# All stages' loops written out, their openings rearranged, and the mask of the first attention moved between engines

## What was changed

The loops of all six stages are written out in Python, so that no stage has a loop, and what a loop counted in registers (addresses, values waited for) is a constant. In the first attention GpSimd adds the mask in all units but those of the first head's first half (28 of 32 in a group), and TensorE adds it in 4. Of the openings, four things change: the first batch's mask is loaded at the end of `front`, into memory held over both stages; in both feed-forwards the low parts of the first pieces of W1 and W2, made on VectorE before the first rows are normalized until now, are made after it, W1's before the first inner product and W2's behind it, with separate waits; Wo of the first feed-forward is placed so that the second layer's key weights can take its memory when it is done; and these key weights are then loaded and split within that feed-forward's last block, beside the query weights, and no longer in `project`.

```diff
@@ -195,11 +195,14 @@
             self.psum = self.ctx.enter_context(nc.psum_tensor("psum", [P, 8, 512], F32))
-            with ExitStack() as memory:
-                self.front(memory)
-            self.end_stage()
-            with ExitStack() as memory:
-                self.biased_attention(memory)
+            with ExitStack() as masks:
+                self.mask_u8 = masks.enter_context(nc.sbuf_tensor("mask_u8", [P, KT, S], U8))
+                self.mask_in = self.kept_sem("mask_in")
+                with ExitStack() as memory:
+                    self.front(memory)
+                self.end_stage()
+                with ExitStack() as memory:
+                    self.biased_attention(memory)
             with ExitStack() as both:
@@ -220,14 +223,13 @@
         RING, WEIGHTS = 8, 4
-        SUMMED = HG - 1
         sb = lambda name, shape, dt=F32: memory.enter_context(nc.sbuf_tensor(f"{name}0", shape, dt))
 ...
         bias = sb("bias", [P, RING, S])
-        mask_u8 = sb("mask_u8", [P, KT, S], U8)
+        mask_u8, mask_in = self.mask_u8, self.mask_in
         mask = sb("mask", [P, KT, S], BF16)
@@ -246,7 +248,7 @@
         bias_in = [sem(f"bias_in{i}") for i in range(RING)]
-        mask_in, mask_made = sem("mask_in"), sem("mask_made")
+        mask_made = sem("mask_made")
         summed = sem("summed")
@@ -260,9 +262,9 @@
-        by_pool = lambda u: place(u)[1] >= HG - SUMMED
-
-        sums_before = lambda it, u: it * 8 * SUMMED + sum(by_pool(x) for x in range(u))
+        by_pool = lambda u: place(u)[1] > 0 or place(u)[2] == 1
+
+        sums_before = lambda it, u: it * sum(by_pool(x) for x in range(U)) + sum(by_pool(x) for x in range(u))
@@ -278,7 +280,7 @@
                     body(eng, 0, g, g == 0, False)
-                with eng.Fori(1, B - 1) as r:
+                for r in range(1, B - 1):
                     for g in range(G):
@@ -349,7 +351,6 @@
                 load_k(0, 0, 0)
-                load_mask(0)
                 for u in range(RING):
@@ -691,7 +692,7 @@
                     body(eng, 0, g, g == 0, False)
-                with eng.Fori(1, RUNS - 1) as r:
+                for r in range(1, RUNS - 1):
                     for g in range(RUN):
@@ -982,7 +983,7 @@
         for name in "qkv":
-            w[name] = head.wq if head and name == "q" else self.split_tensor(memory, f"w{name}{layer}", [P, DC, D])
+            w[name] = {"q": head.wq, "k": head.wk}[name] if head and name != "v" else self.split_tensor(memory, f"w{name}{layer}", [P, DC, D])
         qk_bias = head.qk_bias if head else sb("qk_bias", [P, 2 * DC])
@@ -1185,7 +1186,7 @@
                 iteration(eng, 1, 0, 1, lambda k: project(eng, 0, 0, 0, k))
-                with eng.Fori(1, B - 1) as i:
+                for i in range(1, B - 1):
                     body(eng, i)
@@ -1238,6 +1239,8 @@
                 def final(sp, project):
+                    sp.dma_start(self.mask_u8[:, :, :].bitcast(I32), ins["mask"][0].rearrange("(t p) k -> p t k", p=P)
+                                 ).then_inc(self.mask_in, DMA)
                     store_rows(NB - 1, BPS - 1)
@@ -1720,6 +1723,9 @@
         head = Head()
+        with ExitStack() as place:
+            head.wo = self.split_tensor(place, "ff_wo_of_first", [P, DC, D])
+        head.wk = self.split_tensor(memory, "project_wk", [P, DC, D])
         head.rows = rows = sb("ff_project_rows", [P, 2, TT, D])
@@ -1745,12 +1751,13 @@
         def start(ff_weights):
-            chunks = ins["L3_Wq"].rearrange("(c p) n -> p c n", p=P)
+            chunks = lambda name: ins[name].rearrange("(c p) n -> p c n", p=P)
             head.weights = Weights(self, [[
-                (chunks[:, c:c + 1, :], *(part[:, c:c + 1, :] for part in head.wq), 1 / math.sqrt(DH)) for c in range(DC)]])
+                (chunks(name)[:, c:c + 1, :], *(part[:, c:c + 1, :] for part in w), scale) for c in range(DC)]
+                for name, w, scale in (("L3_Wq", head.wq, 1 / math.sqrt(DH)), ("L3_Wk", head.wk, 1.0))])
             head.constants_in, head.constants_all = self.constants_by(4)
-        def sp(sp, f, free, stored):
+        def sp(sp, f, free, stored, wo_free):
             if f != 1:
@@ -1758,6 +1765,8 @@
                          ).then_inc(head.rows_in[0], DMA)
+            sp.wait_ge(*wo_free)
+            head.weights.load(sp, 1)
             for dst, src in ((gamma[:, :], ins["L3_gamma1"]), (beta[:, :], ins["L3_beta1"]),
@@ -1771,8 +1780,8 @@
         def act(act, f, banks):
-            if 3 <= f < 3 + DC:
-                head.weights.high_part(act, 0, f - 3)
+            if 3 <= f < 3 + 2 * DC:
+                head.weights.high_part(act, *divmod(f - 3, DC))
             if f == 9:
@@ -1796,8 +1805,8 @@
             chain = Chain(dve, head.vec, max(0, min(2 * (f - 4), 2 * TT)))
-            if 4 <= f < 4 + DC:
-                head.weights.low_part(dve, 0, f - 4)
+            if 4 <= f < 4 + 2 * DC:
+                head.weights.low_part(dve, *divmod(f - 4, DC))
             if 4 <= f < 4 + TT:
@@ -1832,8 +1841,8 @@
         proj = self.projection(memory, 1, head=head)
-        weights = Weights(self, proj.weight_groups("L3_", "kv"))
-        proj.until = lambda which: weights.until(which - 1) if which else head.weights.until(0)
+        weights = Weights(self, proj.weight_groups("L3_", "v"))
+        proj.until = lambda which: weights.until(0) if which == 2 else head.weights.until(which)
         rows, gamma, beta, affine = head.rows, head.gamma, head.beta, head.affine
@@ -1845,15 +1854,14 @@
-                for g in range(2):
-                    splits(g)
+                splits(0)
 ...
                 body(eng, 0)
-                with eng.Fori(1, B - 1) as i:
+                for i in range(1, B - 1):
                     body(eng, i)
@@ -1971,8 +1979,9 @@
         sem = lambda name: self.sem(f"ff_{name}{layer}")
-        wo, w1, w2 = (self.split_tensor(memory, f"ff_{name}{layer}", shape) for name, shape in
-                      (("wo", [P, DC, D]), ("w1", [P, DC, F]), ("w2", [P, FC, D])))
+        wo = head.wo if head else self.split_tensor(memory, f"ff_wo{layer}", [P, DC, D])
+        w1, w2 = (self.split_tensor(memory, f"ff_{name}{layer}", shape) for name, shape in
+                  (("w1", [P, DC, F]), ("w2", [P, FC, D])))
         chunks = lambda name: ins[pre + name].rearrange("(c p) n -> p c n", p=P)
@@ -2025,7 +2034,8 @@
-            def schedule(eng, ahead, step, end=lambda *a: None, splits=lambda g: None, next_stage=lambda f: None):
+            def schedule(eng, ahead, step, end=lambda *a: None, splits=lambda g: None, next_stage=lambda f: None,
+                         inner_weights=lambda: None, outer_weights=lambda: None):
@@ -2049,10 +2059,12 @@
                         splits(1)
+                inner_weights()
                 ahead(eng, 0, 0, 0, AFTER)
+                outer_weights()
                 for half in range(BPS):
                     body(eng, 0, half, False)
-                with eng.Fori(1, B - 1) as i:
+                for i in range(1, B - 1):
                     for half in range(BPS):
@@ -2096,7 +2108,7 @@
                 schedule(sp, ahead, lambda *a: None, end, next_stage=lambda f: head.sp(
-                    sp, f, (turned, DC * NB), (stored, DMA * TT * (NB - 1))))
+                    sp, f, (turned, DC * NB), (stored, DMA * TT * (NB - 1)), (out_done, TT * NB)))
                 sp.wait_ge(stored, DMA * TT * NB)
@@ -2106,7 +2118,7 @@
                     if isinstance(n, int) and n == 0 and f % 4 == 0:
-                        pe.wait_ge(weights.split, weights.until(1 + f // 4))
+                        pe.wait_ge(weights.split, weights.until(1 + f // 4) - 1)
                     at = slice(P * f, P * (f + 1))
@@ -2115,6 +2127,8 @@
                     pe.wait_ge(act_low, n * FC + f + 1)
+                    if isinstance(n, int) and n == 0 and f % 4 == 0:
+                        pe.wait_ge(weights.split, weights.until(1 + f // 4))
                     for t in range(TT):
@@ -2323,7 +2337,9 @@
-                schedule(dve, ahead, step, end, splits=lambda g: weights.low_parts(dve, g),
+                schedule(dve, ahead, step, end, splits=lambda g: weights.low_parts(dve, g) if g != 1 else None,
+                         inner_weights=lambda: weights.low_part(dve, 1, 0),
+                         outer_weights=lambda: weights.low_part(dve, 1, 1),
                          next_stage=lambda f: head.dve(dve, f))
```

## The computation

```python
x = adapter_then_layernorm(x, domain_id)          # 512 -> 128 -> expert -> 512
x = rotate(x, theta, phi)
# layer 1
x = ln(x) * (1 + scale) + shift                   # from the time step
q, k, v = heads(x @ Wq + bq), heads(x @ Wk + bk), heads(x @ Wv + bv)
scores = einsum('bhqd,bhkd->bhqk', q / sqrt(32), k) + attention_bias
scores = where(src_mask, -inf, scores)
ctx = softmax(scores) @ v
x = x + (ctx @ Wo + bo)
x = x + gelu2((ln(x) * g2 + beta2) @ W1 + b1) @ W2 + b2
# layer 2: causal attention, the same shape of feed-forward (exact gelu), then
x = x + gate * (layer2(x) - x)
```

## Baseline

| what | value |
|---|---|
| median of three runs | 4223.99 us |
| profiled execution, its own time | 4226.46 us |
| its span | 4224.3 us |
| TensorE busy | 3979.9 us (94%) |
| VectorE, ScalarE, GpSimd busy | 2582.1, 2077.5, 1339.7 us |
| 600 to 800 us (first attention): PE, DVE, ACT, POOL busy | 200.00, 177.26, 169.97, 171.87 us |
| 600 to 1400 us: units of the first attention (exponentials of ScalarE) | 380 |
| 600 to 800 us: DMA engines' busy share, granted clock | 0.95, 1.00 |
| 1500 to 1600 us (opening of the first feed-forward): PE busy, clock | 67.64 us, 0.81 |
| 2350 to 2400 us (opening of the projection): PE busy, clock | 43.00 us, 0.97 |
| 3400 to 3500 us (opening of the second feed-forward): PE busy, clock | 84.84 us, 0.87 |
| last products of the first attention / first of the next stage start | 1522.58 / 1537.34 us |

### Profiler output for the unedited kernel

The page is one execution under the profiler, slowest core; times in us unless marked ns, Lnnn a source line. Parts: engine busy times, 40 slices in busy tenths (PEclk is TensorE's granted clock), DMA queues, the critical chain, the costliest instruction groups (busy, mean ns, idle before and its releaser), DMA issues. The chain is left out here.

```text
span 4224.3 us, 78005 instructions
## 1 busy us (share of the span) xinstructions
PE 3979.9 (94%) x25320; PEld 3037.7 (72%) x25320; DVE 2582.1 (61%) x4885; ACT 2077.5 (49%) x3789; POOL 1339.7 (32%) x1073
## 2 busy tenths in 40 slices
PE   5999899999999969999999999898999879999999
PEld 3777566666666648888888788666666568888887
DVE  8996788888888854333333333588888753333332
ACT  4342788887888842111111233598888731111121
POOL 2110788888798732222222100000000011111111
PEclk8999899999999989999999999999999989999999
DMA  6877999999999950001000388633333230000000
GB/s 222 292 275 276 364 337 329 336 335 310 342 329 337 318 187 30 30 31 33 30 30 33 125 295 299 228 111 138 109 131 120 85 116 30 31 30 31 30 30 20
DMA packets 388104, 714.90 MB, mean 169 GB/s; under 512 B 32116, under 2 KB 184692, under 8 KB 387720
## 3 DMA queue, kind: packets, MB, share of 16 engines
q1 hardware_dynamic: 385944, 708.32, 47.6%
q10 hardware_dynamic: 1776, 1.84, 0.1%
HBM read 517.07 MB, written 192.98 MB: 168 GB/s over the span
## 5 line engine op out<-in xcount | busy, mean ns | idle before, releaser
L2252 DVE TENSOR_TENSOR ff_act_l<-ff_act_full,ff_act_h 128x512 fp32r<-128x512 f32 x256 | 219.9, 859 | 997.5 <-POOL ff_act_h L2220 997.5
L559 POOL TENSOR_TENSOR bias<-bias,mask 128x1024 f32<-128x1024 f32 x384 | 812.8, 2153 | 6.5 <-DMA bias<-bias 4.2
L2186 ACT ACTIVATE ff_act_full<-psum,ff_b 128x512 f32<-128x512 f32 x256 | 176.6, 690 | 1252.3 <-PE psum L92 1252.3
L452 DVE CUSTOM_DVE_ANT_0 shifted<-psum,bias 128x1024 f32<-128x1024 f32 x512 | 620.6, 1212 | 58.5 <-PE psum L384 47.0
L506 ACT ACTIVATE weights<-shifted,least 128x1024 f32<-128x1024 f32 x512 | 589.9, 1152 | 87.5 <-DVE least L452 80.0
L394 PE MATMUL psum<-ident,weights 128*128 128x128 f32 x4096 | 557.5, 279 | 7.9 <-ACT weights L506 4.3
L394 PEld LDWEIGHTS psum<-ident,weights 128*128 128x128 f32 x4096 | 445.3, 141 | 162.3 <-issue 132.2
L2220 POOL TENSOR_SCALAR ff_act_h<-ff_act_full 128x512 fp32r<-128x512 f32 x256 | 162.5, 635 | 1250.7 <-ACT ff_act_full L2186 1250.7
L898 ACT ACTIVATE weights<-shifted,least 128x896 f32<-128x896 f32 (+7 forms) x512 | 395.5, 773 | 88.8 <-DVE least L840 78.2
L461 DVE COPY turned<-psum 128x512 f32<-128x512 f32 x512 | 352.8, 689 | 101.1 <-PE psum L394 101.1
L840 DVE CUSTOM_DVE_ANT_0 shifted<-psum,ahead 128x896 f32<-128x896 f32 (+7 forms) x512 | 378.6, 748 | 50.4 <-PE psum L766 36.1
(11 more groups left out here) (281 smaller groups left out, 7344.2 us busy)
## 6 DMA issues: line engine op xcount, KB each, us to landing
bias<-bias SPq DMA_DIRECT2D x512, 512.0 KB, 5.8
k_stack<-k_stack_rows SPq DMA_DIRECT2D x128, 512.0 KB, 6.6
q_stack_rows<-out_h SPq DMA_DIRECT2D x128, 256.0 KB, 2.5
q_stack_rows<-out_l SPq DMA_DIRECT2D x128, 256.0 KB, 2.6
k_stack_rows<-out_h SPq DMA_DIRECT2D x128, 256.0 KB, 2.7
k_stack_rows<-out_l SPq DMA_DIRECT2D x128, 256.0 KB, 2.8
q_pair<-q_stack_rows SPq DMA_DIRECT2D x64, 512.0 KB, 6.3
q_stack<-q_stack_rows SPq DMA_DIRECT2D x64, 512.0 KB, 5.3
```

The costliest lines, as they stand in the source:

```text
L452: dve.tensor_tensor_reduce(out=shifted[:, u % 2, :], in0=psum[:, bank:bank + 2, :].rearrange("p b n -> p (b n)"), in1=bias[:, u % RING, :] ...
L559: pool.tensor_tensor(bias[:, u % RING, :], bias[:, u % RING, :], mask[:, tile, :], ALU.add).then_inc(summed, 1)
```

## Measured

Change in run time: -1.0%.

The changed kernel takes 4181.39 us (median of 4 runs, 4176.19 to 4182.91) where the kernel before takes 4224.17: a ratio of 0.9896, with a 95% interval of 0.9883 to 0.9908, or 42.8 us less. The profiled execution has a span of 4178.4 us.

A forecast was written before the change was run, and what follows sets the result against it. The prediction took TensorE to bound the first attention, the limit passing to GpSimd nearly at once. Gains of 8 + 9 + 10 + 18 + 4 = 49 us gave 4,175 us, range 4,140 to 4,212.

The forecast's parts named there:

- The loops: All stages: written-out loops remove branches and register work at loop edges, 18 us in all, 9.5 of them in the second attention.
- The estimate for the other stages: Stages other than the second attention: written-out loops save by estimate as much again as its 9.5 us of issue waits.
- The forecast's other reason, work in registers: Loop edges in all stages: written-out loops take away register work as well as branches, within the 18 us for loops.
- The share of the mask: First attention: the limit passes from TensorE to GpSimd nearly at once, leaving 0 to 20 us of gain, taken as 8.
- its sum of work: First attention: with 448 adds for 384, at 2153 ns each, and its other rows, GpSimd has about 1,062 us of work.
- The first mask loaded early: First attention's opening: the first batch's mask is already on chip, so 9 of 14.0 us of waiting come back.
- the remainder: First attention's opening: what stays of the 14.0 us wait after 9 come back, put down to mask making and loading queries.
- The low parts of the weights: Both feed-forward openings: splitting two weight pieces stood on VectorE inside a wait of 10.9 us; 5 us from each, 10 together.
- The key weights: Projection: the key weights split ahead of it give 4 us.
- The way in which it could have ended slower: First attention: GpSimd's add slows or in-order waits idle it 5%; some 60 us more, about 4,240 us; slower had chance 0.07.

## Review

### Why the prediction was right

The main cause of the measured 42.8 us is that the loops were written out: the kernel before with that alone takes 4193.18 us, 28.6 us less. The forecast was 4,175 us, from a sum of 49 us; it came within 6.4 us of the measured 4181.39, with the direction and the range right. That the sum came so near is partly luck: of its five terms only one has the right size, the loops were taken 10.6 us too low, and the other terms together 18 to 20 us too high.

- **The loops (18 us forecast, 28.6 measured).** That time is lost at the edges of loops was right, and the size too small. The forecast took the 9.5 us that the second attention's waits show as "issue" for the whole cost of its loop, and as much again, by estimate, for all other stages. That label stood on two of the loop's five jumps back. By the lengths of its groups (40.8 to 40.9 us elsewhere, 42.4 to 46.4 us at a jump) this loop cost 18.8 us. The estimate for the other stages was about right, but no row stood behind it: the first attention's single jump cost 6.6 us, a pair of query tiles of 23.33 us among pairs of 16.69, and some 3 us were in the rest. In the window of such a jump in the second attention the granted clock is 0.83, behind 4.77 us in which TensorE was idle. The forecast's other reason, work in registers, is minor: groups inside the loop took at most 0.1 us more, and with a loop of four groups a turn, which jumps once, the kernel lost 6.0 us, 4.9 of them at the jump.
- **The share of the mask (8 us forecast, about 0 measured).** That GpSimd would become the limit was right in some groups, and its sum of work was right (1,062 us forecast, 1,051 us busy). The step that failed is to compare the sums of the whole stage, as if slack in one group could be used in another. In most groups TensorE still sets the pace and a pair falls from 16.7 to 16.37 us, 63 pairs at 0.32, 20 us. In the three groups in which GpSimd makes the next mask as well, and in the first one, its work is more than a pair has time for: pairs of 18.0 to 18.2 us, three times 5.2 us and 2 us in the first group, 18 us in all. With the old share of 24 the changed kernel takes 4181.61 us, the same; with 24 in those three groups alone and 28 in the others, 4173.29.
- **The first mask loaded early (9 us forecast, 2.7 by two traces).** The wait of 14.0 us for the mask did go, but TensorE then waited 10.1 us for the first keys, whose load had been hidden under it. The step that failed is the remainder: 5 us were taken for mask making and queries, and when the keys land was not asked. Between two kernels without loops and with the same share, one with the old openings (4193.18 us) and one with the new (4181.61 us), the start of the first attention is 2.7 us shorter.
- **The low parts of the weights (10 us forecast, 7.8 to 10 measured).** Right. With these two pieces put back ahead of the rows the kernel takes 4189.23 us, and each of the two waits for normalized rows is 4.0 us longer.
- **The key weights (4 us forecast, about 0 by the same two traces).** The forecast gave no row for the 4 us, and the move was not run by itself. With it a wait of 4.4 us in the projection's first products is gone, and the projection is 2.7 us shorter, but the feed-forward that now holds the work is 3.2 us longer behind its opening. Why it is longer is not shown.

The way in which it could have ended slower, GpSimd idling as the limit so that the first attention grows by 60 us, did not come: GpSimd's adds kept their 2158 ns (2153 before), and pairs are long only where it has more work than time.

The openings and the share together are the rest: 4193.18 - 4181.39 = 11.8 us, of which the weights' low parts take at least 7.8. This holds without loops. With its loops put back and nothing else, the changed kernel takes 4231.29 us, 6 us more than the kernel before beside it (ratio 1.0016), mostly because each jump of the second attention then costs 6.8 to 7.3 us where it had cost 1.5 to 5.6. So the parts do not simply add up, and 28.6 us is what the loops cost in the kernel before, not in any kernel.

### What to carry to other kernels

Look at a loop's jumps by the spacing of one instruction that comes once a turn, and not by the wait labelled "issue", which showed half of the cost here; where all engines are busy, count some microseconds for each jump back, and write out loops of few turns, or put more work into a turn. See in the DMA rows of each turn whether instructions are loaded again: that differed from turn to turn here, and the dear jumps were those with loads. When work moves to an engine with slack, compare the sums where the engine's other work falls due, group by group: an average over the stage hid that in one group in four the slack was gone. When a wait in an opening is taken away, see what else arrives just after it. When work moves from one stage to another, time both: the projection's gain here came back as a loss in the feed-forward.

### What the runs showed of the hardware that was not expected

- A jump back holds up TensorE, VectorE and ScalarE alike (in the changed kernel with its loops put back they waited 34.2, 9.6 and 10.3 us for nothing but issue in the second attention). In that stage it cost 1.5 to 5.6 us in the kernel before, 4.9 us in a loop of four groups a turn, and 6.8 to 7.3 us at each of five jumps when the loops were put back into the changed kernel; in the first attention of the kernel before it cost 6.6 us. The second attention's source is the same in the kernel before and in the changed kernel with its loops, so the cost hangs on something around it: 18.8 us for five jumps in the one, 36.5 in the other.
- What goes with the cost is the loading of instructions. In the kernel before, the queue that by estimate is TensorE's loaded nine packets in the turns behind two of these five jumps, which cost 5.2 and 5.6 us, and one or none in the turns behind the others, which cost 1.5 to 3.0. In the changed kernel with its loops put back it loaded nine in every such turn. That the loads are the cause, and what decides whether a turn is loaded again, is not shown.
- Entry into a loop and its exit cost nothing that the group lengths show: in the kernel before the groups there take 40.8 to 40.9 us.
- The Trainium skill, "Advanced Engine Details and Errata", section "Sequencer and Instruction Queues", gives about 51 ns for a branch and 108 ns for one with a comparison. By that, as an estimate from the page, all jumps of this kernel together would cost about 1 us. The runs differ: writing out all loops of the kernel before won 28.6 us, so nearly all of a jump's cost lies outside the branch, and the measurement decides.
